# MLP gate and up products, fourth chunk: adapter products moved behind both base products, with the splits, rotary steps and stores around them re-ordered

**Profile.** The page is one execution under the profiler, slowest core; times in us unless marked ns, Lnnn a source line. Parts: engine busy times, 40 slices in busy tenths (PEclk is TensorE's granted clock), DMA queues, the critical chain, the costliest instruction groups (busy, mean ns, idle before and its releaser), DMA issues.

```text
span 1419.1 us, 26368 instructions
## 1 busy us (share of the span) xinstructions
PE 1375.9 (97%) x7830; PEld 1191.3 (84%) x7830; DVE 1021.8 (72%) x2112; ACT 978.1 (69%) x1986; POOL 750.1 (53%) x986
## 2 busy tenths in 40 slices
PE   8999997799999999999999999999999999999888
PEld 7788876688888888888888888888888888888766
DVE  4787775467777777777776777777777777777766
ACT  5667673477777777777767777777777777777643
POOL 4421322475666566656655765566566656665300
PEclk9999999999999999999999999999999999999999
DMA  6786888466333524333343434332334243422144
GB/s 179 249 274 183 280 270 243 116 142 172 67 90 63 116 62 104 73 92 90 61 105 62 97 76 110 60 90 61 104 60 91 71 116 62 96 60 60 31 185 148
DMA packets 256595, 165.80 MB, mean 117 GB/s; under 512 B 157397, under 2 KB 223574, under 8 KB 250950
## 3 DMA queue, kind: packets, MB, share of 16 engines
q1 hardware_dynamic: 250928, 144.51, 39.8%
q0 software_dynamic: 5376, 19.60, 4.8%
q10 hardware_dynamic: 150, 0.01, 0.0%
HBM read 158.66 MB, written 38.94 MB: 139 GB/s over the span
## 4 chain that ended last, share of the span: by engine, by line
PE 80%; POOL 5%; SPq 4%; DMA 3%; ACT 3%; issue 2%; DVE 2%; POOLq 0%; ACTq 0%; DVEq 0%
PE proj_ps L1399 17%; PE sc L1439 15%; PE o_ps L1477 14%; PE ring L1457 9%; PE proj_ps L1493 4%; PE proj_ps L1496 4%; PE proj_ps L1504 4%; PE sc L1184 3%; SPq L344 3%; PE o_ps L1184 3%; PE proj_ps L1184 3%; PE ring L1516 2%; SPq L381 2%; DMA w_raw<-in_WguT 1%; POOL q_sin L680 1%
## 5 line engine op out<-in xcount | busy, mean ns | idle before, releaser
L1964 DVE TENSOR_TENSOR pTl<-ring,pTh 128x512 fp32r<-128x512 f32 x320 | 215.3, 690 | 142.4 <-ACT pTh L992 138.1
L981 ACT ACTIVATE p_sb<-p_sb,bias,rstd 128x640 f32<-128x640 f32 x256 | 235.3, 920 | 53.4 <-DVE bias L1947 53.4
L724 POOL TENSOR_TENSOR rstd<-var,half_neg 128x4 f32<-128x4 f32 x64 | 68.9, 1076 | 301.4 <-DVE var L1996 301.4
L1931 DVE CUSTOM_DVE_ANT_0 p_sb<-sc,mask 128x640 f32<-128x640 f32 x256 | 205.9, 823 | 26.7 <-PE sc L1439 21.0
L992 ACT ACTIVATE pTh<-ring 128x512 fp32r<-128x512 f32 x320 | 184.6, 600 | 27.9 <-PE ring L1457 26.4
L1457 PE MATMUL ring<-ident,p_sb 128*128 128x128 f32 x1280 | 181.4, 272 | 4.2 <-DVE pTl L1964 2.7
L1457 PEld LDWEIGHTS ring<-ident,p_sb 128*128 128x128 f32 x1280 | 152.8, 140 | 31.1 <-DVE pTl L1964 3.2
L1399 PE MATMUL proj_ps<-wh,xh 128*128 128x256 f32 (+1 forms) x484 | 168.2, 348 | 0.7 <-ACT q_sb L1028 0.7
L1439 PE MATMUL sc<-kTh,qTh 128*128 128x320 f32 x512 | 163.4, 319 | 2.9 <-DVE kTl L2038 2.9
L1028 ACT ACTIVATE q_sb<-proj_ps 128x512 f32<-128x512 f32 x64 | 38.3, 598 | 179.2 <-PE proj_ps L1399 170.6
L1399 PE MATMUL proj_ps<-wl,xh 128*128 128x256 f32 (+1 forms) x484 | 161.5, 334 | 0.0
(11 more groups left out here) (268 smaller groups left out, 3637.1 us busy)
## 6 DMA issues: line engine op xcount, KB each, us to landing
v_pages<-in_v_cache POOLq DMA_DIRECT2D x128, 128.0 KB, 3.5
k_pages<-in_k_cache SPq DMA_DIRECT2D x128, 128.0 KB, 3.5
k_raw<-k_pages SPq DMA_DIRECT2D x256, 64.0 KB, 2.8
v_raw<-v_pages SPq DMA_DIRECT2D x64, 256.0 KB, 4.4
rope<-rope_dram SPq DMA_DIRECT2D x64, 256.0 KB, 4.0
inv_row<-inv_dram SPq DMA_DIRECT2D x64, 256.0 KB, 4.4
stage<-in_Wqkv SPq DMA_DIRECT2D x32, 384.0 KB, 4.9
w_raw<-in_WguT SPq DMA_DIRECT2D x19, 512.0 KB, 5.1
```

What stands on the lines that cost most here:

```text
L724: pool.tensor_tensor(rstd[:, u.k % 2, 0:REP], var[:, u.k % 2, 0:REP], half_neg[:, 0:REP], ALU.pow).then_inc(S["q_pow"], 1)
L981: act_e.activation(p_sb[:, p_slot(u, h), :], p_sb[:, p_slot(u, h), :], ACT.Exp, bias=bias[:, h:h + 1], scale=rstd[:, u.k % 2, h:h + 1], ac ...
L1931: v.tensor_tensor_reduce(out=p_sb[:, p_slot(u, h), :].rearrange("p (s k) -> p s k", s=2), in0=score_ps[h % 2][:, :, 0:SPLIT], in1=mask[:, ...
L1964: v.tensor_tensor(pTl[:, c, :], ring[c % 2][:, :], pTh[:, c, :].bitcast(F32), ALU.subtract).then_inc(S["ptl"], 1)
```

**Timings so far.**

- time, median of 3 runs: 1424.15 us (1421.93 to 1427.19)
- the profiled execution: 1420.7 us, its span 1419.1 us, mean granted clock 0.993
- busy TensorE / weight loads: 1375.9 us (97%) / 1191.3 us (84%)
- busy VectorE / ScalarE / GpSimd: 1021.8 us (72%) / 978.1 us (69%) / 750.1 us (53%)
- chain that ended last, by engine: PE 80%, POOL 5%, SPq 4%, DMA 3%, ACT 3%, issue 2%, DVE 2%
- first half of the MLP: roughly the first 100 us of the span
- TensorE busy in 0 to 30, 30 to 60, 60 to 90 us: 26.41, 26.49, 30.00 us

**Reference program.**

```python
B, H, F, RANK = 8, 512, 1376, 16
def lora_add(base, inp, A, B):
    Ab = A[layer_idx][lora_indices]; Bb = B[layer_idx][lora_indices]
    t = jnp.einsum('bri,bni->bnr', Ab, inp)
    return base + jnp.einsum('bor,bnr->bno', Bb, t) * 0.5
gate = lora_add(jnp.einsum('bnh,fh->bnf', x, W_gate), x, A_gate, B_gate)
up   = lora_add(jnp.einsum('bnh,fh->bnf', x, W_up), x, A_up, B_up)
act  = jax.nn.silu(gate) * up
x = x + lora_add(jnp.einsum('bnf,hf->bnh', act, W_down), act, A_down, B_down)
...
x = x + attention(x, ...)       # rms norm, rotary embedding, paged keys and values, 32 heads on 8
x = x + x @ w_eff.T             # weight quantized by a codebook and exp(scale_log)
x = x + einsum('bsi,boi->bso', x, weight[adapter_ids])
```

**Modification.** In TensorE's list the fourth chunk (n = 3) is taken out of `gate_up`: its gate base and up base products come one behind the other and both adapter products behind them. The split of its B rows moves on ScalarE and on VectorE from iteration n = 2 to the end of iteration n = 1; on ScalarE it now stands where `angles` stood, and `angles` moves to the end of iteration n = 2. `reduce_angles`, `sines`, `masks`, `rotary_tables` and `codebook` each come one chunk later. On SP the two stores of the scales leave `load_group(0)` and come at q = 10; `load_group(0)` moves from q = 11 to q = 12 and `load_group(1)` from q = 13 to q = 14. No work is added or taken away.

```diff
--- before.py
+++ after.py
@@ -383,15 +383,18 @@
                          ins["k_cache"][bass.ds(pg, 1), :, :, :].rearrange("a s h d -> (a s) (h d)"), k_page_in[b])
                 copied[0] += many
 
+            def store_scales():
+
+                sp.wait_ge(S["scale_exp"], 1)
+                sp.dma_start(scale_dram[0].rearrange("g (a n) -> (g a) n", n=C * HID // P), scales[:, 0, :]
+                             ).then_inc(S["put"], 16)
+                sp.wait_ge(S["scale_inv"], 1)
+                sp.dma_start(scale_dram[1].rearrange("g (a n) -> (g a) n", n=C * HID // P), scales[:, 1, :]
+                             ).then_inc(S["put"], 16)
+
             def load_group(g):
 
                 if g == 0:
-                    sp.wait_ge(S["scale_exp"], 1)
-                    sp.dma_start(scale_dram[0].rearrange("g (a n) -> (g a) n", n=C * HID // P), scales[:, 0, :]
-                                 ).then_inc(S["put"], 16)
-                    sp.wait_ge(S["scale_inv"], 1)
-                    sp.dma_start(scale_dram[1].rearrange("g (a n) -> (g a) n", n=C * HID // P), scales[:, 1, :]
-                                 ).then_inc(S["put"], 16)
                     sp.wait_ge(S["rope_ready"], 4)
                     sp.wait_ge(S["mask_ready"], 1)
                     sp.wait_ge(S["put"], PUT_SCALES)
@@ -434,12 +437,12 @@
                         load_x_chunk(1, c)
                 if 8 <= q < 12:
                     load_wd(q - 8)
-                if q == 11:
-                    load_group(0)
+                if q == 10:
+                    store_scales()
                 if 12 <= q < 19:
                     load_wd(q - 8)
-                if q in (13, 16, 20):
-                    load_group({13: 1, 16: 2, 20: 3}[q])
+                if q in (12, 14, 16, 20):
+                    load_group({12: 0, 14: 1, 16: 2, 20: 3}[q])
                 if 19 <= q:
                     load_wd(CH + q - 19)
                 if q == 18:
@@ -907,14 +910,16 @@
                 high_act(n - 1)
                 if n == FC - 1:
                     copy_delta(0)
-                if n >= 2:
+                if n >= 3:
                     high_wb(n + 1)
-                if n == 6:
+                if n == 7:
                     sines()
                 if FC - 3 <= n < FC - 1:
                     split_wd(n - (FC - 3))
                 silu(n)
                 if n == 1:
+                    high_wb(3)
+                if n == 2:
                     angles()
 
 
@@ -1331,8 +1336,13 @@
             up_base(2)
             lora_out(2, 0)
             lora_out(2, 1)
+            gate_base(3)
+            up_base(3)
+            lora_out(3, 0)
+            lora_out(3, 1)
             for n in range(3, FC):
-                gate_up(n)
+                if n > 3:
+                    gate_up(n)
                 if n == 3:
                     lora_down(0)
                     lora_down(1)
@@ -1837,21 +1847,23 @@
                 if n >= 3:
                     low_w(n + 1)
                 low_act(n - 1)
-                if n >= 2:
+                if n >= 3:
                     low_wb(n + 1)
                 if FC - 3 <= n < FC - 1:
                     split_wd(n - (FC - 3))
-                if 2 <= n < 6:
-                    reduce_angles(*divmod(n - 2, 2))
-                elif n == 6:
+                if 3 <= n < 7:
+                    reduce_angles(*divmod(n - 3, 2))
+                elif n == 7:
                     masks()
-                elif n == 7:
+                elif n == 8:
                     rotary_tables(0)
-                elif n == 8:
+                elif n == 9:
                     rotary_tables(1)
-                elif n == 9:
+                elif n == 10:
                     codebook()
                 gated(n)
+                if n == 1:
+                    low_wb(3)
 
 
             low_x(1, 0)
```

**Effect.** About level: a run takes 0.29% less time than it did.

| | before | after |
|---|---|---|
| time, median of 18 runs | 1421.72 us (1416.9 to 1501.15) | 1416.9 us (1413.56 to 1420.99) |
| ratio | | 0.9971, 95% interval 0.9958 to 0.9984 |
| the profiled execution's span | 1419.1 us | 1416.8 us |
| TensorE busy, mean granted clock | 1375.9 us, 0.993 | 1377.9 us, 0.991 |

One run of the kernel before, at 1501.15 us, was slow and is left out of the ratio. The change makes the kernel faster by 0.29%, about 4.1 us of 1421.7 (the medians of the table lie 4.8 us apart).

The account below looks back on a forecast made before the run. TensorE's order of work was taken to set the pace, with one hole: 3.0 + 2.4 = 5.4 us, less a new wait of about 1 us, net 4.5. So 1424.15 - 4.5 = about 1419.6 us, range 1413.5 to 1426.

Parts of the forecast that it names:

- The terms of the sum: TensorE at the fourth chunk: 3.0 us plus 2.4 us makes 5.4 us; a new wait gives back part, net 4.5 us.
- The hole: TensorE's 2.99 us wait for the B rows at the fourth chunk's gate adapter product; the up base product would fill it.
- the slow clock: Up base product behind the idle time takes 5.1 us, a later one 2.74; the 2.4 us would go.
- The new wait: TensorE waits about 1 us at the third chunk's down adapter product, as the angle step precedes its activation split.
- The rows were to be split about 2 us earlier: The fourth chunk's B rows are split about 2 us earlier, so that neither the wait nor the slow clock is left.
- the rotary steps have room on VectorE: The moved rotary steps fit on VectorE, busy 26.74 of 30 us, so the shift from 60 us carries on.
- Carried on through SP's line: Second half: SP's line, which later paces the down products, is released by VectorE's chunk work and moves earlier with it.
- by the same amount: SP's line in the second half moves earlier by as much as VectorE's work of the chunks does; net gain 4.5 us.
- Stores worth nothing: The stores move earlier with SP's line; their re-ordering by itself is worth nothing.
- The way to the other side: Strongest way to a slower kernel: clock falls again, later group loads delay SP or transfers; about 1427 us. Slower by over 0.5%: 0.07.
- the clock falling again at the new wait: At the third chunk's down adapter product the new wait lowers TensorE's clock again, giving 2.4 us back.
- later group loads that push SP's line: Later group loads push SP's line or the transfers into the second half's weights, some 5 us more.

**Why the prediction was right, and where its steps missed.**

The forecast was 1419.6 us, no change beyond half a per cent, by a gain of 4.5 us; measured were 1416.9 us and a ratio of 0.9971 (0.9958 to 0.9984), a gain of 4.1 us. (The time of before was 1424.15 us in the three runs that the forecast started from and 1421.72 in 18, which is 2.4 of the 2.7 us by which the absolute time lies lower.)

**Main cause.** The measured gain is the closing of one hole in TensorE's line at the fourth chunk of the MLP's first half, together with the half clock behind it. Before the change TensorE waited 2.99 us for the split B rows (37.4 to 40.4 us) and then ran the up base product at a granted clock of 0.50, 5.1 us instead of 2.7. After it the two base products run on without a gap at 1.00, a wait of 1.13 us comes later, and the stretch from the end of the fourth chunk's gate base product to the fifth chunk takes 6.39 us instead of 11.24: 4.85 us less. By the second half's adapter input products 4.34 us of these are left, and 4.36 in a second trace of the changed kernel. The clocks of the timed runs point the same way: on one chip the mean granted clock averaged 0.9891 over 23 runs of the kernel before and 0.9918 over 12 of the changed one, where the 6.8 us at 0.50 in the trace of the kernel before (from inside the hole to 46.2 us) make 0.0024 of its span; on another chip it averaged 0.9901 over 35 runs of the kernel before and 0.9914 over 12 of the changed one with SP's line as before, only half of that.

**Which part does it.** The forecast said that the new order fills the hole and that the rows come earlier, and did not ask which of the two is needed. In the traces either of them closes the first hole, and neither closes the wait behind it:
- With TensorE's order alone the hole shrank to 0.36 us, but a wait of 2.72 us appeared at the third chunk's down adapter product, the clock fell behind it, and at the start of the second half only 1.48 us were gained (ratio 0.9988, 0.9971 to 1.0006).
- With the B rows split ahead alone the hole shrank to 0.41 us, a wait of 2.31 us stood at the same product, the clock held, and 3.42 us were gained (ratio 0.9998, 0.9982 to 1.0013).
- With rows, rotary steps and stores changed but TensorE's old order, both waits were about 0.4 us, and 3.72 and 3.74 us were gained in two traces (timed: 0.9994, 0.9979 to 1.0009, and 0.9979, 0.9965 to 0.9993).

What makes the second wait long is on VectorE's line: the first `reduce_angles` step (39.82 to 41.88 us with the rows alone, 39.82 to 41.99 with the order alone) stands in front of the third chunk's activation product. Moving the rotary steps on a chunk, on top of the early rows, takes that wait from 2.31 to 0.42 us. The new order of products, the change's most visible part, is worth about 0.6 us once the rows are ready and the rotary steps moved, all of it at the eleventh chunk. Between rows alone and order alone the traces differ mainly by the clock: an estimate from the 3.3 us or more at 0.50 behind the order's wait is about 1.7 us lost, and without it order alone would have gained about 3.2 us, near the 3.42 of the rows. The order with the rotary steps moved, but without the early rows, was not run, so it is not shown that the early rows are needed.

**The terms of the sum.** The hole (3.0 us) and the slow clock (2.4 us) were read from the trace and both went. The new wait at the third chunk's down adapter product, which ScalarE's angle step in front of the fifth chunk's weight split was to cause, was foretold as about 1 us and is 1.13, behind that step. These terms give 4.3 to 4.4 us (the forecast wrote 4.5); the stretch gave 4.85, since the fourth chunk's adapter products, for which the sum had no term, also got shorter: two ran behind the hole at half clock and two after the up base, 0.88 us together, and all four now take 0.48 in one piece. The rows were to be split about 2 us earlier; they are whole 3.4 us earlier (40.27 to 36.90), 0.8 of it from ahead of the fourth chunk. Nothing hung on that size.

**The step that missed** is that the rotary steps have room on VectorE. VectorE's 26.74 busy of 30 us is an average; what counts is what stands in front of the one operation TensorE waits for. Moved on by a chunk, the seven codebook operations (90.70 to 92.11 us) came in front of the last chunk's activation product, and TensorE waited 0.75 us at its down adapter product. With the codebook in its old place (B rows or order alone) this wait was absent. It cost about a sixth of what the fourth chunk gave. That the net came out near the forecast is partly luck: this miss, the adapter products' shorter time and a wait of 0.24 us at the fifth chunk that also went largely cancel.

**Carried on through SP's line:** right in direction and in what releases it, not in "by the same amount". VectorE's last `prep` operation releases SP's first store of the third block's weight (138.44 to 138.45 us in the kernel before), and that store came 5.14 us earlier: the 4.34 us and the 0.80 from ahead of the fourth chunk. The third store came only 4.09 us earlier.

**Stores worth nothing:** in the first half right, behind it not borne out by the traces. With SP's line put back as it was, SP stood for 7.6 us before the rotary tables, and the time at the start of the second half was the same to the hundredth (66.81 us). But from the first to the third of those stores SP's line took 70.24 us, against 71.40 and 71.69 with the new order, which is the 1.05 us that the change loses there. The ratio of 0.9981 (0.9967 to 0.9994) against 0.9971 for the whole change doesn't show it, so for the time of the kernel "nothing" still stands.

**The way to the other side** named the clock falling again at the new wait, and later group loads that push SP's line, some 5 us, to about 1427 us (a time beyond the forecast's own range, which ended at 1426). The first didn't come in the changed kernel: the clock held at 1.00 through the wait of 1.13 us. It did come with the order alone, at the wait of 2.72 us. The second came with about 1 us in place of 5, as just told.

**What stays open.** The timed runs do not rank the parts as the traces do. The order alone (median 1417.79 us, traced in an execution of 1421.63 at a mean clock of 0.989, where its twelve averaged 0.992) was timed no slower than the B rows alone (1420.6, traced in an execution of 1414.27 at 0.995, where its twelve averaged 0.991), and the two intervals overlap. So the fall of the clock behind the order's second wait may not be the usual case. With the B rows alone the trace gained 3.4 us and the timed runs hardly anything. It may be that in other executions the clock falls at its wait of 2.31 us, as it did at 2.72; only one execution was traced, so this isn't shown. For the changed kernel without the order, too, the first set of timed runs lies under what both traces show. Why the new order on SP costs 1.1 us of its line is open as well.

**What to carry to other kernels.**

A wait is closed for good only if the work that comes next is ready as well: with the consumer's order changed alone, or its operand made early alone, a wait of 2.3 to 2.7 us stood 5 to 7 us later behind another product. Give the operation that TensorE waits for its place in front of side work on the engine that makes it, and look where the side work lands, since seven tiny operations in front of the last chunk's product cost 0.75 us. Price a hole with the half clock that stood behind it: here 3.0 us of idle time cost 5.4.

**What the runs showed of the hardware.**

The granted clock did not follow the length of the idle time alone. It fell at idle stretches of 2.99 us (0.50 for the whole next product, 5.1 us) and 2.72 us (0.50 for at least 3.3 us behind it), and held through 2.31 and 1.13 us; each is one execution. But in the stretch of 2.99 us it fell about 2 us after the idle time began (worked out from its mean of 0.84 over 37.40 to 40.40 us), while with the B rows alone it outlasted 2.31 us. The slow matmuls of 512 columns were 12 in the one and about 6 in the other. The Trainium skill, page "TensorE: Matmul & The Clock Gate", section "What's actually happening", says of the start of a kernel that the number of slow matmuls there changes from run to run; no run here shows this for one and the same kernel in the first half, as these two traces are of different kernels.

From SP's issue of the first attention weights to attention's first product the time of one and the same kernel differed by 2.3 us in two executions, and over eight traces of six kernels the stretch took 40.2 to 44.7 us, as much as the whole change is worth. In the 18 timed runs of the changed kernel the eight with a mean granted clock of 0.994 or more averaged 1415.6 us, the six with 0.990 or less 1419.2 us. A single profiled span can't rank kernels that differ by 0.3%: the longer of the two profiled spans of the changed kernel (1420.1 us) is longer than that of the kernel before (1419.1). Intervals inside the first half, from one product to another, repeated within 0.03 us in both pairs of traces.
